# A state-space and mixture-of-experts block on one core: routing prepared on token rows, weight halves in pieces, and a reordered scan start

**Profiler page.** How to read it: one execution, slowest core, us unless ns; L and a number is a source line. 1 busy time by engine, 2 the same in 40 slices (tenths; PEclk the granted TensorE clock), 3 DMA queues, 4 the chain that set the end, 5 groups by cost and what they waited for, 6 DMA issues and landing times.

```text
span 1439.8 us, 18666 instructions
## 1 busy us (share of the span) xinstructions
PE 1163.7 (81%) x6720; PEld 892.2 (62%) x6720; DVE 1110.2 (77%) x1351; ACT 982.7 (68%) x1548; POOL 890.5 (62%) x446
## 2 busy tenths in 40 slices
PE   4958787876878777999986787878578887689997
PEld 3447677435767635777633677763367776467774
DVE  3579999658999948756555899986499998586563
ACT  3668898376899753555466899955679994555555
POOL 1049999224999945565502699980279996555653
PEclk8969999987999997999997899999799999899999
DMA  6103333011333310000001133320123331000000
GB/s 160 33 23 102 104 104 103 8 33 38 105 104 105 91 30 1 1 1 1 1 29 33 59 103 105 104 72 0 33 75 106 105 104 52 1 0 1 1 1 29
DMA packets 52013, 77.74 MB, mean 54 GB/s; under 512 B 6257, under 2 KB 18514, under 8 KB 51922
## 3 DMA queue, kind: packets, MB, share of 16 engines
q1 hardware_dynamic: 51922, 76.56, 17.5%
HBM read 73.92 MB, written 2.62 MB: 53 GB/s over the span
## 4 chain that ended last, share of the span: by engine, by line
DVE 38%; PE 35%; issue 15%; ACT 8%; POOL 3%; SPq 0%; DMA 0%; DVEq 0%; POOLq 0%; ACTq 0%
DVE hs L1120 28%; PE ps L934 19%; POOL hs L433 3%; PE ps L840 3%; DVE dBu L1105 3%; PE ps L877 2%; PE ps L732 2%; PE ps L855 2%; ACT dBu L468 1%; ACT dBu L470 1%; PE ps L864 1%; PE ps L706 1%; PE ps L926 1%; DVE eq L1178 1%; ACT sp L533 1%
## 5 line engine op out<-in xcount | busy, mean ns | idle before, releaser
L433 POOL TENSOR_TENSOR hs<-hs,work 128x1024 f32<-128x1024 f32 x256 | 612.9, 2395 | 116.3 <-DVE hs L1120 92.4
L789 PE MATMUL ps<-ident,hs 128*128 128x128 f32 x2048 | 281.3, 281 | 127.0 <-POOL hs L433 127.0
L564 ACT ACTIVATE tok<-work,A_s 128x1024 f32<-128x1024 f32 x256 | 292.5, 1143 | 84.0 <-DVE hs L1120 70.9
L789 PEld LDWEIGHTS ps<-ident,hs 128*128 128x128 f32 x2048 | 222.0, 142 | 185.1 <-POOL hs L433 170.7
L546 ACT ACTIVATE dBu<-sp,BT 128x256 f32<-128x256 f32 x768 | 330.4, 494 | 0.0
L1120 DVE TENSOR_TENSOR_SCAN hs<-tok,hs,ps 128x512 f32<-128x512 f32 x256 | 312.7, 1262 | 3.9 <-PE ps L750 3.0
L1120 DVE TENSOR_TENSOR_SCAN hs<-tok,ps 128x512 f32<-128x512 f32 x256 | 297.3, 1202 | 10.8 <-issue 10.6
L750 PE MATMUL ps<-ident,dBu 128*128 128x128 f32 x2048 | 273.7, 279 | 18.0 <-ACT dBu L546 9.2
L438 POOL TENSOR_TENSOR glo<-dBu,ghi 128x512 fp32r<-128x512 f32 x144 | 188.3, 1308 | 144.7 <-ACT ghi L641 144.4
L750 PEld LDWEIGHTS ps<-ident,dBu 128*128 128x128 f32 x2048 | 239.7, 145 | 20.9 <-ACT dBu L546 10.8
L934 PE MATMUL ps<-xhi,w_parts 128*128 128x512 f32 x576 | 193.8, 418 | 2.9 <-ACT dBu L649 2.2
(11 more groups left out here) (154 smaller groups left out, 1323.9 us busy)
## 6 DMA issues: line engine op xcount, KB each, us to landing
work<-C_rows SPq DMA_DIRECT2D x256, 256.0 KB, 3.1
tok<-in_L_attn_x SPq DMA_DIRECT2D x4, 512.0 KB, 5.6
w_s<-in_L_ffn_w SPq DMA_DIRECT2D x2, 1024.0 KB, 9.2
out<-tok SPq DMA_DIRECT2D x4, 512.0 KB, 3.2
dBu<-in_L_attn_in_proj_w SPq DMA_DIRECT2D x1, 512.0 KB
C_rows<-hs SPq DMA_DIRECT2D x8, 64.0 KB, 1.9
w_s<-in_L_ffn_sw SPq DMA_DIRECT2D x3, 128.0 KB, 4.3
dBu<-in_L_attn_out_proj_w SPq DMA_DIRECT2D x1, 256.0 KB
```

What stands on the lines that cost most here:

```text
L433: nc.gpsimd.tensor_tensor(slot(hC, k), slot(hs, k), Cn[:, k % DEEP, :].unsqueeze(1).broadcast_to([P, HF, BANK]), ALU.mult).then_inc(hC_rea ...
L564: act.activation(dA[:, (j % 2) * HF + f, :], delta[x_][:, f, :], ACT.Exp, scale=A_s[:, l, f, n:n + 1]).then_inc(dA_ready, 1)
L789: ins = nc.tensor.matmul(y_block(c, b, f), slot(hC, k)[:, f, b * P:(b + 1) * P], ident[:, :], is_transpose=True, start=n == 0 and b % 2 == ...
```

**Timings so far.**

| | us |
|---|---|
| median of 3 runs | 1439.78 |
| lowest, highest | 1435.43, 1439.85 |
| profiled execution, its own time | 1441.83 |
| its span in the trace | 1439.8 |
| PE busy | 1163.7 (81%) |
| DVE busy | 1110.2 (77%) |
| ACT busy | 982.7 (68%) |
| POOL busy | 890.5 (62%) |

**Computes.**

```python
def selective_scan(u, delta, A, B, C, D):
    def step(h, inp):
        d_t, B_t, C_t, u_t = inp
        dA = jnp.exp(d_t[..., None] * A)
        h = dA * h + (d_t * u_t)[..., None] * B_t[:, None, :]
        y = jnp.einsum('bdn,bn->bd', h, C_t)
        return (h, y)
    ...
for i in range(2):          # h = h + mamba_block(rmsnorm(h)), per layer:
    ...                     # in-projection, 5-tap convolution, silu, x-projection,
    delta = jax.nn.softplus(dlt @ Wdt.T + bdt)
    y = selective_scan(xs, delta, A, B, C, D) * jax.nn.silu(res)
    ...                     # out-projection
x = _layernorm(x + rmsnorm(h, norm_f_w))
logits = xf @ router_w.T + experts_bias
rw, sel = jax.lax.top_k(logits, 2)
rw = jax.nn.softmax(rw, axis=-1)
cw = (jax.nn.one_hot(sel, E) * rw[..., None]).sum(axis=1)
eo = jax.nn.silu(einsum('td,edh->teh', xf, w1)) * einsum('td,edh->teh', xf, w3)
moe_out = jnp.einsum('te,teh,ehd->td', cw, eo, w2)
x = _layernorm(x + moe_out + shared_out)
```

**Patch.** At the start of a scan TensorE turns du of batch 0 by halves of the inner width, the first half once its du is there; GpSimd's last product of batch 1 waits until VectorE has made batch 0's du; and ScalarE makes unit 0's product ahead of its copy of the second turned block. Ahead of the experts the rounded halves of w2 and w3 are made earlier, `lower` works expert by expert and bank by bank, batch 0 is routed first and its units begin before batch 1's logits, and the routing weights are split in three bfloat16 parts on token rows (64 elements a partition) and turned together, batch 0's at unit 2 and batch 1's at unit 10. Batch 1's exponential stands at unit 4 of ScalarE's loop with two table loads, and its shares at unit 6 of VectorE's.

```diff
 sg, prod = (dBu[:, 2 + r, :].rearrange("p (a t) -> p a t", t=BANK) for r in range(2))
-combT = [stat[x][0:E, :] for x in pair]
-wmid = [xn[x][0:E, PAD:PAD + L].bitcast(BF16)[:, 0:L] for x in pair]
+parts = [xn[x][:, PAD:PAD + TB * 3 * BC].rearrange("p (t q) -> p t q", q=3 * BC) for x in pair]
+rounded = [xn[x][:, PAD + TB * 3 * BC:PAD + TB * 3 * BC + TB * E].bitcast(BF16).rearrange("p (k t e) -> p k t e", k=2, e=E) for x in pair]
 loaded = sem("loaded")
...
                 pool.wait_ge(delta1_ready, (p * NL + l) * HF + f + 1)
+                if f == HF - 1:
+                    pool.wait_ge(dve_done, at(dve_of, p, f"du1{l}0"))
                 nc.gpsimd.tensor_tensor(du[1][:, f, :], delta[1][:, f, :], u[1][:, f, :], ALU.mult).then_inc(du1_ready, 1)
...
             pool.wait_ge(act_done, at(act_of, p, f"{name}hi"))
-            lower(w_parts[:, a, 1, :], experts[name], w_parts[:, a, 0, :]).then_inc(parts_made, 1)
+            for e in range(EX):
+                own = slice(e * H, (e + 1) * H)
+                ins = lower(w_parts[:, a, 1, own], experts[name][:, own], w_parts[:, a, 0, own])
+            ins.then_inc(parts_made, 1)
+        weights_low("w2", 2)
+        weights_low("w3", 1)
         weights_low("w1", 0)
-        weights_low("w3", 1)
         for x_ in pair:
             pool.wait_ge(act_done, at(act_of, p, f"xhi{x_}"))
-            lower(xlo[x_][:, :], h[x_][:, :], xhi[x_][:, :]).then_inc(parts_made, 1)
-        weights_low("w2", 2)
+            for c in range(NC):
+                own = slice(c * BANK, (c + 1) * BANK)
+                lower(xlo[x_][:, own], h[x_][:, own], xhi[x_][:, own]).then_inc(parts_made, 1)
         for i in range(MOE):
...
                 decays(0, 1)
+                products(0)
                 keep_first_du()
-                products(0)
                 products(1)
...
             act.activation(w_parts[:, a, 0, :], experts[name], ACT.Copy).then_inc(act_done, 1)
-        for x_ in pair:
-            squares(x_, h[x_][:, :], f"h{NL - 1}")
+        weights_high("w2", 2)
+        squares(0, h[0][:, :], f"h{NL - 1}")
+        act.wait_ge(dve_done, at(dve_of, p, f"gated{NC - 1}{NL - 1}1"))
+        weights_high("w3", 1)
+        squares(1, h[1][:, :], f"h{NL - 1}")
         for x_ in pair:
...
         weights_high("w1", 0)
-        weights_high("w3", 1)
         for x_ in pair:
...
             act.activation(xhi[x_][:, :], h[x_][:, :], ACT.Copy).then_inc(act_done, 1)
-        weights_high("w2", 2)
-        for x_ in pair:
+        def second_share(x_):
             act.wait_ge(dve_done, at(dve_of, p, f"dm{x_}"))
             act.activation(ex2[x_][:, :], dm[x_][:, :], ACT.Exp).then_inc(act_done, 1)
+        second_share(0)
         act.preload_act_table_set(SILU)
...
         for i in range(MOE):
+            if i == 10:
+                for c in range(NC):
+                    act.wait_ge(pe_done, at(pe_of, p, "combT1" if c else "turned1"))
+                    act.activation(bcs[1][:, c * BANK:(c + 1) * BANK], ps[0:3 * BC, 2 * c, :], ACT.Copy).then_inc(act_done, 1)
             act.wait_ge(gate_made, p * MOE + i + 1)
...
             if i == 1:
-                for x_ in pair:
-                    act.wait_ge(pe_done, at(pe_of, p, f"combT{x_}"))
-                    act.activation(combT[x_], banks(4 + 2 * x_, 2)[0:E, :], ACT.Copy).then_inc(act_done, 1)
+                act.wait_ge(pe_done, at(pe_of, p, "combT0"))
+                act.activation(bcs[0][:, :], banks(4, 2)[0:3 * BC, :], ACT.Copy).then_inc(act_done, 1)
+            if i == 4:
+                act.preload_act_table_set(LOGEXP)
+                second_share(1)
+                act.preload_act_table_set(SILU)
             if i >= 1:
...
             x_, c = divmod(q, NC)
-            if x_ == 0:
-                pe.wait_ge(dve_done, at(dve_of, p, f"du1{l}0"))
-            else:
-                pe.wait_ge(du1_ready, (p * NL + l + 1) * HF)
-                kept_du(pe, p, l, c)
+            pe.wait_ge(du1_ready, (p * NL + l + 1) * HF)
+            kept_du(pe, p, l, c)
             for b in range(BLOCKS):
...
             turn_B(l)
-            turn_du(0)
-            turn_du(1)
+            for f in range(HF):
+                pe.wait_ge(dve_done, at(dve_of, p, f"du{f}{l}0"))
+                for q in range(NC):
+                    for b in range(BLOCKS):
+                        at_ = q * BANK + b * P
+                        ins = nc.tensor.transpose(ps[:, 2 * q + b // 2, ((b % 2) * HF + f) * P:((b % 2) * HF + f + 1) * P],
+                                                  du[0][:, f, at_:at_ + P], ident[:, :])
+                    if f == HF - 1:
+                        ins.then_inc(du_turned, 1)
             turn_product(0)
...
             average(x_, stat[x_])
-        for x_ in pair:
-            pe.wait_ge(dve_done, at(dve_of, p, "x21"))
+        def logits(x_, bank):
+            pe.wait_ge(dve_done, at(dve_of, p, f"x2{x_}"))
             for t in range(TB):
-                ins = nc.tensor.matmul(ps[:, 4 + x_, t * E:(t + 1) * E], h[x_][:, t * P:(t + 1) * P], rwT[:, :], start=True, stop=True)
+                ins = nc.tensor.matmul(ps[:, bank, t * E:(t + 1) * E], h[x_][:, t * P:(t + 1) * P], rwT[:, :], start=True, stop=True)
             ins.then_inc(pe_done, 1)
-        def turn_weights():
-            for x_ in pair:
-                pe.wait_ge(dve_done, at(dve_of, p, f"comb{x_}"))
-                for t in range(TB):
-                    ins = nc.tensor.transpose(ps[0:E, 4 + 2 * x_ + t // 4, (t % 4) * P:(t % 4 + 1) * P], comb[x_][:, t, :], ident[:, :])
-                ins.then_inc(pe_done, 1)
-            pe.wait_ge(act_done, at(act_of, p, "combT1"))
+        def turn_weights(x_, blocks, bank):
+            for t in blocks:
+                ins = nc.tensor.transpose(ps[0:3 * BC, bank + (t - blocks[0]) // 4, (t % 4) * P:(t % 4 + 1) * P], parts[x_][:, t, :], ident[:, :])
+            ins.then_inc(pe_done, 1)
         def spread_weights(i):
             x_, c, e, _ = unit_of(i)
-            pe.wait_ge(dve_done, at(dve_of, p, f"wparts{x_}"))
+            pe.wait_ge(act_done, at(act_of, p, f"combT{x_}"))
             nc.tensor.matmul(ps[:, 4 + weighing(i) % 2, :], sel[:, e:e + 1].broadcast_to([3 * BC, P]),
...
             ins.then_inc(down_made, 1)
-        pe.wait_ge(parts_made, p * PARTS + 3)
+        pe.wait_ge(act_done, at(act_of, p, "lna1"))
+        logits(0, 6)
+        pe.wait_ge(parts_made, p * PARTS + 4)
         for i in range(MOE):
             x_, c, e, m = unit_of(i)
-            if i == LAG:
-                pe.wait_ge(parts_made, (p + 1) * PARTS)
+            if (x_, i % (NC * EX * HM)) != (0, 0) and i % (NC * EX * HM) in (0, HM):
+                pe.wait_ge(parts_made, p * PARTS + 4 + 2 * x_ + c)
+            if i == 1:
+                logits(1, 7)
             if i == 2:
-                turn_weights()
+                pe.wait_ge(dve_done, at(dve_of, p, "part10"))
+                turn_weights(0, range(TB), 4)
+                pe.wait_ge(act_done, at(act_of, p, "combT0"))
             if i >= 2:
                 pe.wait_ge(prod_made, p * MOE + i - 1)
+            if i == 10:
+                pe.wait_ge(dve_done, at(dve_of, p, "part11"))
+                turn_weights(1, range(TB // 2), 0)
+                turn_weights(1, range(TB // 2, TB), 2)
+                pe.wait_ge(act_done, at(act_of, p, "combT1"))
             tokens = chunks(xhi[x_])[c], chunks(xlo[x_])[c]
...
         for x_ in pair:
+            nc.vector.memset(xn[x_][:, PAD:PAD + TB * 3 * BC], 0.0).then_inc(dve_done, 1)
+        for x_ in pair:
             dve.wait_ge(act_done, at(act_of, p, f"rstda{x_}"))
...
             return v[:, :].unsqueeze(2).broadcast_to([P, TB, E])
-        for x_ in pair:
+        def route(x_):
             dve.wait_ge(experts_loaded, 16 * (len(loads) - LAYERS))
             dve.wait_ge(pe_done, at(pe_of, p, f"logits{x_}"))
-            nc.vector.tensor_tensor(lg[x_][:, :, :], ps[:, 4 + x_, 0:TB * E].rearrange("p (t e) -> p t e", e=E),
+            nc.vector.tensor_tensor(lg[x_][:, :, :], ps[:, 6 + x_, 0:TB * E].rearrange("p (t e) -> p t e", e=E),
                                     ebias[:, :].unsqueeze(1).broadcast_to([P, TB, E]), ALU.add).then_inc(dve_done, 1)
...
             nc.vector.tensor_tensor(dm[x_][:, :], top[x_][1][:, :], top[x_][0][:, :], ALU.subtract).then_inc(dve_done, 1)
-        for x_ in pair:
+        def shares(x_):
             dve.wait_ge(act_done, at(act_of, p, f"rexp{x_}"))
...
             nc.vector.tensor_tensor(comb[x_][:, :, :], pick[x_][0][:, :, :], pick[x_][1][:, :, :], ALU.add).then_inc(dve_done, 1)
-        def split_weights(x_, step):
-            if step == 0:
-                dve.wait_ge(act_done, at(act_of, p, f"combT{x_}"))
-                nc.vector.tensor_copy(bcs[x_][0:E, :], combT[x_]).then_inc(dve_done, 1)
-            elif step == 1:
-                own(f"whi{x_}")
```

(43 more changed lines are left out.)

**Estimate beforehand.** Both changed stretches were taken to lie on the path that sets the end, with the expert loop bound by TensorE without gaps; 1439.8 - 16 (four scan starts) - 7 (two expert passes) gave about 1417 us, range 1408 to 1428 us.

**Outcome.** The kernel now needs 0.93% less time.

| | before | after |
|---|---|---|
| median, us | 1439.78 (5 runs) | 1427.05 (5 runs) |
| lowest, highest | 1435.43, 1441.15 | 1423.81, 1427.69 |
| ratio | | 0.9907, 95% interval 0.9893 to 0.9921 |
| profiled execution: its own time, its span | 1441.83, 1439.8 | 1423.81, 1422.0 |
| busy PE, DVE | 1163.7, 1110.2 | 1172.5, 1080.9 |

The change makes the kernel faster by 12.7 us. The two profiled executions lie 18.0 us apart, because that of before was a slow one of its kind and that of after the fastest; so the traces tell where time went, and the medians how much.

The account below looks back on a forecast made before the run.

Parts of the forecast that it names:

- the scan term: Four scan starts: 4.0 us saved at each, 16 us in all.
- the expert term: Two ways into the expert loop: net 3.4 us saved per pass, 7 us in all.
- holding GpSimd back saves 2.0 us of VectorE's du at each scan: Scan start: VectorE's du of unit 0 takes 1.23 us instead of 3.25 us once GpSimd's product waits; about 2.0 us.
- The rest of a start: Scan start: eight of 16 transposes run earlier, 1.84 us; ScalarE's copy leaves the front of the first product, net about 0.6 us.
- a scan starts about 4 us sooner: Each scan start: savings of 4.4 us, less 0.4 us for new collisions, counted as 4.0 us.
- the first matmul that spreads the routing weights comes some 9 us sooner in each pass: Way into the expert loop: first spread of weights at about 1262 instead of 1270.70, some 9 us earlier per pass.
- the expert loop gives back 5.6 us in each pass: Expert loop: stalls of about 2.6 us at unit 10, 2.5 us at unit 6 and 0.5 us at unit 4.
- each pass nets 3.4 us: Expert stage: some 9 us earlier on the way in, less the loop's stalls, net 3.4 us per pass.
- VectorE's burst of twelve operations in a row: Expert loop, unit 6: twelve small VectorE operations for batch 1 go beyond the slack by about 2.5 us.
- The way to the other side: Delayed GpSimd product collides, loop stalls exceed 10 us per pass, scans gain 1 us each: about 1446 us; slower given 0.03.
- The reading of the slow compare: Ahead of the experts: one compare took 6.26 us, as long as GpSimd's lowering beside it; its peers some 0.25 us.

**Why the prediction was right in its direction and the gain about half as large.**

The forecast was 1417 us (1408 to 1428): 16 us from four scan starts and 7 us from two expert stages. The kernel took 1427.05 us, 12.7 us less than before, near the upper end of the range. The main cause of the gain is the start of the scan: those three edits alone took 1426.82 us where the kernel before took 1437.99 us (ratio 0.9928, interval 0.9900 to 0.9956). The expert edits alone took 1439.33 us (1.0011, 0.9996 to 1.0025): nothing. So both terms were too large: by the medians the scan term by 4.8 us (11.2 for 16), and the expert term by nearly all of its 7 us.

**That holding GpSimd back saves 2.0 us of VectorE's du at each scan: right.** The du took 3.25 us beside GpSimd's product and 1.23 us after it; without the wait the ratio went from 0.9907 to 0.9962, some 8 us for four scans. The rest of a start, TensorE's transposes by halves and ScalarE's order, was forecast at 2.4 us and brought 2.2 us in each of the four; no run separates the two. The Trainium skill, in "SBUF — State Buffer", section "Who interferes with whom", says that a VectorE instruction with two SBUF inputs contends with a GpSimd instruction that reads SBUF; the trace agrees, with 3.25 us against 1.23 us.

**That a scan starts about 4 us sooner: right in the trace, too large in the time.** In the trace of the kernel with the scan edits alone the scans start 4.8, 4.2, 3.9 and 4.2 us sooner, against a term of 4.0; 17 us in sum. The medians give 11.2 us. Of the difference of 5.9 us, 4.4 us is the pair of executions that were profiled: that of before ran 3.8 us above its median, that of the new kernel 0.6 us below. Another 1.5 us is given back on the way to the end of the program, most of it in the second scan of pass 1. What the profiled execution of before lost its 3.8 us to stays open.

**That the first matmul that spreads the routing weights comes some 9 us sooner in each pass: near in pass 1, too large in pass 2.** It came 8.0 and 6.4 us sooner after the scan's end. On the way in of pass 2 the granted clock was 0.78, against 0.90 in pass 1. Unit 1 of the experts ran at the lower level (1.2 GHz, 1.20 us for two matmuls) in pass 2 and at the full one (2.4 GHz, 0.62 us) in pass 1.

**That the expert loop gives back 5.6 us in each pass: right in size.** It gave back 6.3 and 5.1 us. TensorE idled 2.46 us behind the twelve small operations that make batch 1's routing weights (forecast 2.5), 0.50 us behind ScalarE's two table loads (0.5), and spent or lost 1.8 us on turning batch 1's weights at unit 10 (2.6). What was not forecast is that in pass 1 it came back from the 2.46 us at the lower level, and took 1.05 us for two matmuls for the next 3.6 us; in pass 2 the clock stayed at 1.00.

**That each pass nets 3.4 us: this step failed.** Pass 1 nets 8.0 - 6.3 - 1.6 = 0.1 us and pass 2 6.4 - 5.1 = 1.3 us, some 1.4 us where 7 us were forecast. The 1.6 us was lost between pass 1's loop and the next du, where nothing was edited but the du: the same 152 matmuls were busy 54.35 us, against 52.69 us before. The sum treated TensorE's clock as given. It moved against the change in three stretches: on the way in of pass 2, behind the stop of pass 1, and after that loop.

**VectorE's burst of twelve operations in a row was priced at its visible stop alone: too little.** With the twelve operations spread one to a unit (and the turn that they feed at unit 18) the kernel took 1414.45 us (ratio 0.9848, interval 0.9812 to 0.9884). With the turn alone at unit 18 it took 1425.73 us (0.9904), like the full change. With the burst spread, the expert edits alone reached 0.9898 (0.9871 to 0.9926) instead of 1.0011. So it is shown that the burst costs what the expert edits gain. No run placed the whole burst at a later unit, so that it is the spreading, and not the later place, is argued and not shown.

Where the burst costs it is shown for the loop alone. From the first spread to the last unit the loop took 156.3 to 158.1 us in the four kernels with the burst and 153.6 to 153.8 us in the two with it spread, in both passes: 2.6 us where the clock stayed up behind the stop, 4.3 us where it fell. That makes 6.9 us between the full change and the same with the burst spread, of 8.5 us by the ratios and 12.6 us by the medians. The rest lies outside the loops, and there the traces do not agree. From pass 1's loop to the next du the full change took 3.0 us more (clock 0.90, and 0.95 with the burst spread), but with the expert edits alone spreading the burst saved only 0.7 us there. On the way into pass 2's experts the full change took 1.6 us more (clock 0.78, and 0.90 with the burst spread), but the expert edits alone took 51.9 us there with the burst and without. What moves the clock in these two stretches stays open; no run held it fixed.

**The way to the other side** was priced at 1446 us, for a loop whose stalls exceed 10 us in each pass and scans that gain 1 us each. These figures do not give it: 10 us of stalls against 9 us of gain on the way in is a loss of 1 us a pass, and 1439.8 - 4 + 2 is about 1438 us. The loops lost 6.3 and 5.1 us.

**The reading of the slow compare** ahead of the experts was loose. It took 6.26 us, but the GpSimd instruction beside it took 5.24 us; the compare had begun during the one before.

**What to carry to other kernels.**

Work that nobody needs soon belongs in single operations between the steps of a loop that TensorE bounds, and not in one burst, even of operations of 0.2 us: spreading twelve of them changed the worth of the rework of the expert stage from nothing to 15 us. When a change adds a stop of TensorE, look at the granted clock behind it before pricing it: a stop of 2.46 us cost 4.3 us in the pass where the clock fell, and 2.6 us where it did not. And where VectorE and GpSimd work side by side on SBUF operands ahead of a critical step, let the one that is needed first go alone.

**What the runs showed of the hardware that was not expected.**

A compare of 64 elements a partition on VectorE lasted through two GpSimd instructions in the kernel before: it began at 1248.47, within one that ended at 1249.50, and ended at 1254.73, just behind the second (1249.41 to 1254.65). The two on GpSimd in the timeline of the kernel before, pass 2:

```profile
1244.74 4.76 POOL L438 TENSOR_TENSOR xlo<-h,xhi 128x1024 fp32r<-128x1024 f32 x2
...
1249.41 5.24 POOL L438 TENSOR_TENSOR w_parts<-w_s,w_parts 128x2304 fp32r<-128x2304 f32 x1
```

With GpSimd's work in pieces of 512 elements (1.28 us each, two of them ending at 1231.85 and 1233.10) such operations ended just behind a piece, at 1231.93 and 1233.18, and took 0.96 and 1.22 us.

A switch of ScalarE's table costs 1.28 us, and with the gaps around it 1.3 us, here: the timeline of the kernel after, ScalarE at unit 4 of pass 2, has

```profile
1249.22 1.28 ACT L666 ACT_TABLE_LOAD   x1
...
1250.51 0.21 ACT L643 ACTIVATE ex<-dm 128x8 f32<-128x8 f32 x1
...
1250.74 1.28 ACT L668 ACT_TABLE_LOAD   x1
...
1252.03 0.63 ACT L653 ACTIVATE ghi<-dBu 128x512 fp32r<-128x512 f32 x1
```

The Trainium skill, in "ScalarE: Activation LUTs", section "What ACT_TABLE_LOAD costs", adds a drain of some 1380 ns to a load of 1283 ns; the trace agrees with the load and shows gaps of 0.01 and 0.02 us before and behind a load, where the drain would be, and the measurement decides.

The scan of 64 units, the same instructions in every kernel, took between 167.4 and 170.0 us from its first recurrence to its last over the traces: differences of 1 to 2 us in one scan are not to be read as effects of an edit.
